# The mixing stage rewritten into the scan stage's block, in chunks of 372 columns

### What is the reference?

```python
h = _L0_tok_ref(x, ...)                        # three scan layers
h = h + _L0_attn_ref(_layernorm(h), ...)       # S5, complex scan over 93 steps
h = h + _L0_ffn_ref(_layernorm(h), ...)
# S5:  Bu = B_bar u;  xs = scan(Lambda_bar, Bu);  ys = 2 Re(C xs) + D * u
# FFN: idx = argmax(xf @ router_w.T + router_b)
#      relu(relu(xf @ W1[idx] + b1[idx]) @ W2[idx] + b2[idx])     (64 -> 16 -> 64)
```

### Which lines change?

- `mixer_stage` is dropped; its work stands in `tower` (the former `ssm_stage`), in the same block, with its tiles laid over the buffers of the scan stage (`u`, `hT`, `z_sb`, `spread`, `parts`, and the PSUM banks).
- Chunks are 372 columns, 16 of them, one bank a tile. Step i runs part A of chunk i, the S5 output of chunk i-1, norm and router of chunk i-2, and the experts of chunk i-3.
- Centering is a matmul with `I - mean` in place of a mean matmul and a subtraction; D * u is a matmul with a diagonal into the output's bank.
- The mask is a matmul of the cold (not chosen) rows with -1e30, added into the hidden bank before the ReLU; the VectorE product per expert tile is gone, and ScalarE's ReLU writes `hid` itself.
- The order of one step is given by the two functions `step` in the diff, the first of TensorE, the second of VectorE; ScalarE's is: copies of the mask, squares, two ReLUs, the inverse deviations, six ReLUs.
- Router biases come by one matmul in place of six (per 744 columns, two in place of six).
- Weights are loaded while the last scans run; all but the last two chunks of h are loaded before the scan stage's last output is stored. Steps 0 and 1 stand ahead of the scan stage's last output on TensorE and ScalarE.

```diff
+            def up(half, c, k):
+                if k >= 2 or not known_below(c, 1):
+                    pe.wait_ge(B["relu"], TILES * c + k - 1)
+                mm(bank_h[k % 2], w1[:, P * k:P * (k + 1)], uB[half], stop=False)
+                if k == 0:
+                    pe.wait_ge(B["copied"], 2 * c + 2)
+                mm(bank_h[k % 2], expand[:, k, :], coldT, start=False).then_inc(B["hid"], 1)
+
+            def down(c, k):
+                if k == 0:
+                    if not known_below(c, 1):
+                        pe.wait_ge(B["fin"], c)
+                    mm(bank_o, b2, hot, stop=False)
+                pe.wait_ge(B["relu"], TILES * c + k + 1)
+                mm(bank_o, w2[:, P * k:P * (k + 1)], hid[k % 2], start=False, stop=(k == TILES - 1)).then_inc(B["down"], 1)
+
+            def step(half, i):
+                a, y, b, e = [stage(i, lag) for lag in range(4)]
+                if a is not None:
+                    center(A, a, bank_x)
+                if b is not None:
+                    center(B, b, bank_xb[:, 0:W0])
+                if e is not None:
+                    up(1 - half, e, 0)
+                    up(1 - half, e, 1)
+                if a is not None:
+                    variance(A, a, bank_v, sqA)
+                if b is not None:
+                    variance(B, b, bank_vb[:, 0:W0], sqB)
+                if e is not None:
+                    down(e, 0)
+                    up(1 - half, e, 2)
+                    down(e, 1)
+                    up(1 - half, e, 3)
+                if y is not None:
+                    output(y)
+                if e is not None:
+                    down(e, 2)
+                    up(1 - half, e, 4)
+                if a is not None:
+                    drive(a)
...
+                if b is not None:
+                    route(half, b)
...
+                    down(e, 6)
+                if b is not None:
+                    turn(b)
+                if e is not None:
+                    down(e, 7)
+
+            pe.wait_ge(m_load, 16 * N_WEIGHTS)
+            pe.wait_ge(m_set, 3)
+            pe.wait_ge(m_cn, 3)
+            pe.wait_ge(s_scan, PAIRS * gbase[LAYERS])
+            mix_steps(pe, FIRST_STEPS, step)
             times_D(LAST, None)
             for i in range(3):
                 to_channels(LAST, i)
...
+            mix_steps(pe, OTHER_STEPS, step)
...
+            def rectify(c, k):
+                act.wait_ge(B["hid"], TILES * c + k + 1)
+                if k >= 2 or not known_below(c, 1):
+                    act.wait_ge(B["down"], TILES * c + k - 1)
+                nc.scalar.activation(hid[k % 2], bank_h[k % 2], ACT.Relu, bias=b1[:, k:k + 1]).then_inc(B["relu"], 1)
...
+                if a is not None:
+                    scale(A, a, bank_x, rsA, uA)
+                if b is not None:
+                    scale(B, b, bank_xb[:, 0:W0], rsB, uB[half])
+                if y is not None:
+                    add_output(y)
+                if a is not None:
+                    products(a)
+                if b is not None:
+                    pick(b)
+                if a is not None:
+                    scans(a)
+                if e is not None:
+                    finish(e)
+                if a is not None:
+                    turn_back(a)
```

More of the change, by code:

```diff
@@ L34 @@
 COLS_Z = KB * CG * TB
+T3 = LENGTHS[2]
+SEQS = W0 // T3
+TOK = 124
+NTOK = W0 // TOK
+E_FFN, H_FFN = 32, 16
+EXP_PER_TILE = P // (2 * H_FFN)
+TILES = E_FFN // EXP_PER_TILE
+COLD = -1e30
+TWO_PI = 6.283185307179586
+C1 = 6.28125
+C2 = 0.0019350051879882812
+C3 = TWO_PI - C1 - C2
+ROUND = 12582912.0
+PI_LO = 3.1415925
 EXPS_ON_JOINT_TABLE = 6
@@ L87, in ssm_stage @@
         hT = [sb(f"hT{i}", [P, (EPT + 1) * W0]) for i in range(2)]
-        z_sb = [sb(f"z_sb{i}", [P, KB, TB, D]) for i in range(2)]
+        z_flat = [sb(f"z_sb{i}", [P, KB * TB * D]) for i in range(2)]
+        z_sb = [z[:, :].rearrange("p (k t e) -> p k t e", k=KB, t=TB) for z in z_flat]
         yT = sb("yT", [CG * TB, KB, P])
@@ L117, in ssm_stage @@
                                               sem("y_out_done"), sem("h_stored"))
+        chunks = groups[-1]
+        h3 = z_flat[0]
+        w1, w2 = u[0][:, 0:TILES * P], u[0][:, TILES * P:2 * TILES * P]
+        b_re, b_im, c_re, c_im, center_w, mean_w, s5_diag = [
+            u[0][:, 2 * TILES * P + i * P:2 * TILES * P + (i + 1) * P] for i in range(7)]
+        expand_f, b2 = u[1][0:2 * E_FFN, 0:TILES * P], u[1][0:2 * E_FFN, 1024:1152]
+        rw, rb, rev = u[1][:, 1152:1216], u[1][0:1, 1216:1408], u[1][:, 1408:1600]
@@ new lines, in tower @@
+        c_re2, c_re2n, c_im2n = [u[1][:, 1600 + i * P:1600 + (i + 1) * P] for i in range(3)]
+        ones_row, b1 = u[1][0:1, 1984:2112], u[1][:, 2112:2120]
+        DEC, times = u[1][:, 2120:2492], u[1][:, 2492:2585]
+        s5c, col, eps = u[1][:, 2585:2588], u[1][:, 2600:2624], u[1][:, 2624:2625]
+        q = [u[2][:, i * W0:(i + 1) * W0] for i in range(4)]
+        hid = [u[2][:, i * W0:(i + 1) * W0] for i in (4, 5)]
+        fin, hot = u[2][:, 6 * W0:7 * W0], u[2][0:2 * E_FFN, 7 * W0:8 * W0]
@@ new lines, in tower @@
+        T1R, T1I, COS, SIN, ang, red, kk, half_sin, tt0, tt1 = [u[3][:, i * T3:(i + 1) * T3] for i in range(10)]
+        cold_rows = u[3][:, 960:960 + (NTOK + 1) * 2 * E_FFN]
+        eq, score = [u[3][:, 1248 + i * 192:1248 + (i + 1) * 192] for i in range(2)]
+        top, top2 = [u[3][:, 1640 + i * 6:1640 + (i + 1) * 6] for i in range(2)]
+        work = [hT[0][:, i * W0:(i + 1) * W0] for i in range(17)]
+        sqA, lnA, rsA, uA, sqB, lnB, rsB = work[0:7]
+        uB, pr = work[7:9], work[9:13]
@@ new lines, in tower @@
+        wr, wi, zr, zi = work[13:17]
+        expand = spread[0:2 * E_FFN, 0:TILES, :]
+        coldT = parts[0:2 * E_FFN, 0, :]
+        bank_x, bank_v = db[0][:, 0:W0], db[0][:, BANK:BANK + W0]
+        bank_xb, bank_vb = db[1][:, 0:BANK], db[1][:, BANK:2 * BANK]
+        bank_y = db[2][:, 0:W0]
+        bank_h = [db[2][:, BANK:BANK + W0], zb[:, 0:W0]]
+        bank_o = prep[:, 0:W0]
+        m_load, m_h3, m_small, m_expand = sem("m_weights_loaded"), sem("m_h_loaded"), sem("m_small_loaded"), sem("m_expand_cast")
@@ new lines, in tower @@
+        m_tab, m_acol, m_abig, m_chain, m_tables = (sem("m_tables_step"), sem("m_cols_exp"), sem("m_sins"),
+                                                    sem("m_dve_chain"), sem("m_tables_done"))
+        m_cn, m_set = sem("m_c_scaled"), sem("m_consts_set")
+        A = {n: sem("A_" + n) for n in ("xc", "sq", "var", "log", "rstd", "u", "bu", "du", "prod", "w", "z", "qpool", "qdve", "y", "h")}
+        B = {n: sem("B_" + n) for n in ("xc", "sq", "var", "log", "rstd", "u", "logits", "pick", "coldT", "copied",
+                                        "hid", "relu", "down", "fin", "out")}
@@ new lines, in tower, with chunk, stage, mix_steps @@
+        N_WEIGHTS, N_SMALL = 14, 3
+        def chunk(c):
+            return h3[:, bass.ds(c * W0, W0)]
+        def stage(i, lag):
+            if isinstance(i, int) and not 0 <= i - lag < chunks:
+                return None
+            return i - lag
+        def mix_steps(eng, steps, body):
+            for i in steps:
+                if isinstance(i, int):
+                    body(i % 2, i)
+                else:
+                    with eng.Fori(2, chunks // 2 - 1) as k:
+                        for half in range(2):
+                            body(half, 2 * k + half)
@@ L118, in ssm_stage @@
+        FIRST_STEPS, OTHER_STEPS = (0, 1), (2, 3, None, *range(chunks - 2, chunks + 3))
         block = ctx.enter_context(nc.Block())
@@ L263, in _ @@
             layer_bodies(sp, body)
+            scans = PAIRS * G(LAST)
+            sp.wait_ge(s_scan, scans + 3 * PAIRS // 4)
+            for dst, src in ((s5c, io["s5c"]), (times, io["times"]), (b1, io["b1"])):
+                sp.dma_start(dst, src).then_inc(m_small, 16)
+            for dst, name in ((center_w, "center_w"), (mean_w, "mean_w"), (b_re, "b_re"), (b_im, "b_im"), (s5_diag, "s5_diag"),
+                              (c_re, "c_re"), (c_im, "c_im"), (rw, "rw"), (rb, "rb"), (rev, "rev"), (expand_f, "expand"),
+                              (b2, "b2"), (w1, "w1"), (w2, "w2")):
+                sp.dma_start(dst, io[name]).then_inc(m_load, 16)
+            first = chunks - 2
+            sp.wait_ge(s_diag, 16 * TB * G(LAST))
+            sp.wait_ge(s_store, 16 * G(BEFORE_LAST))
+            sp.dma_start(h3[:, 0:first * W0], hs[-1][:, 0:first * W0]).then_inc(m_h3, 16)
             store_h(BEFORE_LAST)
@@ L270, in _ @@
             sp.wait_ge(s_store, 16 * gbase[LAYERS])
+            sp.dma_start(h3[:, first * W0:chunks * W0], hs[-1][:, first * W0:]).then_inc(m_h3, 16)
+            with sp.Fori(0, chunks) as c:
+                sp.wait_ge(B["fin"], c + 1)
+                sp.dma_start(out_dram[:, bass.ds(c * W0, W0)], fin).then_inc(B["out"], 16)
+            sp.wait_ge(B["out"], 16 * chunks)
         @block.tensor
```

(275 more changed lines are left out.)

372 lines of the change are left out of this document (7 added, 365 removed).

### Where does the old version spend its time?

The page is one execution under the profiler, slowest core; times in us unless marked ns, Lnnn a source line. Parts: engine busy times, 40 slices in busy tenths (PEclk is TensorE's granted clock), DMA queues, the critical chain, the costliest instruction groups (busy, mean ns, idle before and its releaser), DMA issues. The chain is left out here.

```text
span 6547.1 us, 115398 instructions
## 1 busy us (share of the span) xinstructions
PE 5116.2 (78%) x35469; PEld 2105.1 (32%) x35469; DVE 6051.5 (92%) x3973; ACT 4956.5 (76%) x10122; POOL 5860.3 (90%) x932
## 2 busy tenths in 40 slices
PE   6878787877878787877878777777777777774787
PEld 2333333333333333333333333333333333331444
DVE  7999999999999999999999999999999999996443
ACT  6888888888888888888888888888888888884222
POOL 7999999999999999999999999999999999994110
PEclk9898989889898989899898998898999999996888
DMA  7888888888887878887787887787888888884000
GB/s 237 259 262 259 263 260 266 261 262 260 260 262 259 263 259 264 260 265 261 259 262 262 259 261 257 260 263 259 264 262 267 261 266 263 262 262 130 5 7 7
DMA packets 560033, 1561.78 MB, mean 239 GB/s; under 512 B 171954, under 2 KB 318002, under 8 KB 559730
## 3 DMA queue, kind: packets, MB, share of 16 engines
q1 hardware_dynamic: 559858, 1559.96, 73.3%
HBM read 1469.03 MB, written 90.59 MB: 238 GB/s over the span
## 5 line engine op out<-in xcount | busy, mean ns | idle before, releaser
L662 POOL TENSOR_TENSOR u<-u,Bt 128x2976 f32<-128x2976 f32 x896 | 5788.7, 6495 | 168.6 <-DMA u<-dx_rows 165.8
L627 DVE TENSOR_TENSOR_SCAN hT<-decay,u 128x744 f32<-128x744 f32 x3584 | 5771.4, 1683 | 136.2 <-ACT decay L468 110.4
L468 ACT ACTIVATE decay<-decay,a_neg 128x371 f32<-128x371 f32 (+2 forms) x7168 | 3636.0, 554 | 616.0 <-PE decay L296 584.0
L296 PE MATMUL decay<-stk,spread 96*128 96x371 bf16 (+2 forms) x7168 | 1914.8, 355 | 1241.8 <-DVE hT L627 1146.7
L314 PE MATMUL z_bank<-hT,Cst 128*32 128x256 f32 x21504 | 1617.3, 423 | 5.2 <-DVE hT L627 3.3
L296 PEld LDWEIGHTS decay<-stk,spread 96*128 96x128 bf16 x7168 | 447.9, 100 | 2805.5 <-DVE hT L627 2600.3
L477 ACT COPY z_sb<-z_bank 128x512 f32<-128x512 f32 x1344 | 805.7, 599 | 385.5 <-PE z_bank L314 385.0
L314 PEld LDWEIGHTS z_bank<-hT,Cst 128*32 128x32 f32 x21504 | 597.3, 116 | 783.7 <-issue 527.3
L1094 POOL TENSOR_TENSOR wr<-pr 128x744 f32<-128x744 f32 x8 | 14.1, 1760 | 395.6 <-DVE pr L1017 395.6
L324 PE MATMUL z_bank<-stk,spread 96*128 96x372 bf16 x1341 | 332.2, 362 | 0.0
L395 PE MATMUL prep_bank<-tmap,yT 64*128 64x32 f32 (+3 forms) x1344 | 252.0, 313 | 13.3 <-DMA yT<-y_rows 13.3
(11 more groups left out here) (164 smaller groups left out, 2599.6 us busy)
## 6 DMA issues: line engine op xcount, KB each, us to landing
u<-dx_rows SPq DMA_DIRECT2D x3584, 372.0 KB, 4.1
delta_parts<-parts SPq DMA_DIRECT2D x112, 279.0 KB, 6.4
stk<-delta_parts SPq DMA_DIRECT2D x112, 279.0 KB, 5.4
y_rows<-z_sb SPq DMA_DIRECT2D x1792, 12.0 KB
yT<-y_rows SPq DMA_DIRECT2D x112, 192.0 KB, 4.4
dx_rows<-dx SPq DMA_DIRECT2D x112, 186.0 KB, 2.6
xT<-in_x SPq DMA_DIRECT2D x64, 186.0 KB, 4.3
xP<-in_x SPq DMA_DIRECT2D x64, 186.0 KB, 4.1
```

What stands on the lines that cost most here:

```text
L296: nc.tensor.matmul(slot[:, e, :, 1:], spread[0:PARTS * QR, TILES_G * q + er // TILES_G, :], src[:, er % TILES_G, :, 1:], start=True, stop= ...
L468: last = nc.scalar.activation(bank, bank, ACT.Exp, scale=a_neg[:, l, c:c + 1])
L627: nc.vector.tensor_tensor_scan(hT[q % 2][:, i * PAIR:(i + 1) * PAIR], pair_slot(p), u[c % RING][:, part * PAIR:(part + 1) * PAIR], 0.0, AL ...
L662: tt(here, here, Bt[buf][:, :].unsqueeze(1).broadcast_to([P, 2 * HALVES * CHUNK, W0]), ALU.mult).then_inc(s_u, 1)
```

### How fast was the old version?

| | TensorE | VectorE | ScalarE | GpSimd |
|---|---|---|---|---|
| busy, us | 5116.2 | 6051.5 | 4956.5 | 5860.3 |
| share of the span | 78% | 92% | 76% | 90% |

### Did it help?

The edit saved 2.6% of the run time.

| | median, us | runs, us | ratio to before, 95% interval |
|---|---|---|---|
| before | 6550.08 | 6547.21 to 6554.59 (4) | |
| after | 6375.73 | 6374.90 to 6385.31 (4) | 0.9739 [0.9727, 0.9751] |

The profiled execution after took 6375.66 us, its span is 6373.7 us, at a mean granted clock of 0.911 (0.898 before). The span is 173.4 us shorter. The last scan ends at 5966.8 us (5971.0 before), so 4.3 us lie ahead of it, in scan code that the change leaves alone; behind it 576.1 us have become 406.9.

The account below looks back on a forecast made before the run. TensorE was taken to bound the mixing steps, with only its waits going. Tables, first steps, last output, 13 full steps, tail and store summed to 420 us behind 5971: span 6391, plus 2 gives 6393 us, range 6363 to 6435.

Parts of the forecast that it names:

- What bounds the stretch: Behind the last scan: TensorE bounds the steps, 48.4 of 60 us busy; its work hardly changes, only its waiting goes.
- What hides the waits: Mixing steps: with chunks i to i-3 interleaved, each TensorE wait has several matmuls ahead of it, leaving TensorE nearly gapless.
- Full step: Mixing stage, 372 columns: 22.8 us of TensorE work, 23.5 us a step with some loss; 13 full steps 306 us.
- Start: Behind the last scan: tables 18 us, steps 0 and 1 about 20, last output 5, step 2 about 15.
- Tail: End of the mixing stage: steps 16 to 18 without part A about 52 us, last store 4 us.
- Scan stage: Ahead of the mixing stage: code and, by assumption, time unchanged, the last scan ending at 5971.0 us.
- The way to slower: ScalarE and VectorE in strict four-chunk order: each step waits some 37 us, 16 steps 592 us, near 6660; slower 0.02.

### Why was the prediction right?

The prediction was 6393 us (6363 to 6435), the time 6375.73. The main cause of the measured outcome is the engines' order, in which four chunks stand interleaved: with the old order of two chunks put back and everything else kept, the kernel took 6533.03 us, 157 us more, of the 174 us gained. The earlier start is worth 42 us by the same reckoning (6417.56 us without it). The two come to more than 174 because what is left of the change without them made the kernel slower than before, 6565.54 us.

- **What bounds the stretch.** It said that TensorE bounds the mixing steps, that its work hardly changes, and that only its waits go. Right. Behind the S5 tables TensorE was busy 378 of 389 us, against 400 of 520 from the first chunk on before, and VectorE 8.4 of 23.05 us a step. With the old two-chunk order put back TensorE's 1210 matmul records took 430 of 544 us, so of the 155 us between the two orders 103 are idle time and 52 are the same matmuls at a lower granted clock (0.86 against 0.98).
- **What hides the waits.** It put them down to interleaving four chunks. Right: the waits in front of the S5 output, the mask transposes and the drive (3.3, 2.2 and 1.1 us a step) come back with the old order and are the only ones listed for TensorE there, and full steps go from 23.05 to 32.93 us. The narrower tiles and VectorE's lighter load do not do it without the order: with the old order, and with weights and h loaded only behind the scan stage's last store, the kernel took 6565.54 us, 0.3% slower than before.
- **Full step.** It took 23.5 us a step, with some loss; measured were 23.05, with none. This is the term with the largest error: 13 steps took 299.6 us, not 306. That it is so close is in part luck, as errors of its parts cancel: the 28 float32 and 8 bf16 matmuls of a step took 19.4 and 2.1 us (by their starts from 6157.45 to 6180.50 us) where it had 18.9 and 1.6, while router and transposes took 1.21 and 0.32 against its 2.3, and its loss of 0.7 us did not come.
- **Start.** It put 18 us for the tables, 20 for steps 0 and 1, 5 for the scan stage's last output, 15 for step 2. Measured were 17.7, 18.3, 3.2 and 13.3. The 18 us hold by two errors that cancel: 12.4 for the tables' own chain and 5.6 ahead of it, where 9.9 and 7.8 were measured. The other three were put down without working, so that they came near is luck as far as is known. With loads and first steps put back behind the last store the kernel took 6417.56 us, 42 more.
- **Tail.** It put 52 us for steps 16 to 18 and 4 for the last store, without working too; measured were 51.9 and 3.0. In all the sum was 13 us too long, half of it in the full steps.
- **Scan stage.** It assumed an unchanged time; the last scan ended 4.3 us earlier in the profiled run. Kernels with the same scan code ended it anywhere within 9 us, so no part of the change is shown to have caused this; as far as is known it is chance.
- **The way to slower.** It feared that strict orders on ScalarE and VectorE would make each step wait out a chain of 37 us. That did not come: full steps run without a listed wait of TensorE. (Its 6660 us for that case is not worked out; 16 steps of 37 us beside its other terms give some 6644.) But the danger is real in small: with a VectorE product per expert tile added, the one product that stood behind two scans cost TensorE 1.16 us in every step (6397.32 us, full steps 24.47); moved ahead of them that wait was gone (6384.15 us, full steps 23.40), and 0.35 us a step stayed against the change.

With the old order put back, the eight records of the S5 output took 5.30 us behind a wait of 3.15 us, at a granted clock of 0.50 (1.2 GHz), and 4.23 us behind one of 3.32; in the new order, with no wait ahead of them, they took 2.77 us at 1.00 (2.4 GHz). The Trainium skill, "TensorE: Matmul & The Clock Gate", section "HAM oscillation — how this bites in real kernels", says that waits between bursts of matmuls (there on DMA) can return the array to its slower clock each time round, so that a burst begins slow. The traces agree, here with waits on VectorE.

Open: whether three chunks would do, how much of the order's gain is the number of chunks under way and how much the sequence within a step (putting the old order back changed both), whether the new order gains as much at 744 columns, and how the 18 us that the rest of the change costs behind the last scan divide among narrower chunks, mask matmul, centering and the single block. None was tried.

### What carries over to other kernels?

Look at the stage and not at the page's shares: VectorE was 92% busy over the span, yet the gain lay in a stage where TensorE waited 120 us. There VectorE's busy time fell from 227 to 159 us with half-width chunks in the old order, and the kernel gained nothing (6565.54 us). When an engine that bounds a stage waits at the ends of serial chains, give its order other chunks' work at just those points; here the waits that went also gave back the clock. In a fixed engine order, place each short operation that the bounding engine waits for ahead of long ones that nobody needs yet: one instruction's place was worth 1.07 us in each full step here.

### What did the runs show of the hardware?

- The clock was a third of what the old order cost: 1210 matmul records took 430 us of busy time in the old order, at a granted clock of 0.86, and 378 in the new one, at 0.98; these 52 us are a third of the 155 between the two orders. In the first two steps of the mixing stage, between 5980 and 6000 us, TensorE was busy 13.8 of 20 us and the granted clock was 0.50, so there it ran at 1.2 GHz throughout.
- A VectorE product of 372 columns took 0.55 us alone and 1.18 us beside a GpSimd product on SBUF (6162.76 us, ending 0.4 us behind GpSimd's 6162.10 + 1.44), with a product per expert tile put back on VectorE. With that product moved ahead of the scans, where no GpSimd operation ran, it took 0.55 us (6164.80 us). The Trainium skill, "SBUF — State Buffer", section "SBUF: two separate sides", calls the port pair that VectorE and GpSimd share an exclusive lock, held for a whole instruction. The trace agrees as far as it shows: the VectorE product ends only behind GpSimd's.
